# Edge attention on a graph: the query-window loads move from SyncE's queue, four at a time, to ScalarE's queue, one in each step

## The chip, the cores and the metric

One core of a Trainium2 chip runs the whole program. The metric is device time of one execution in microseconds, the median of several runs. Engines are named as in the profile: PE (TensorE matmul), PEld (TensorE weight load), DVE (VectorE), ACT (ScalarE), POOL (GpSimd), SP (SyncE). A name with a q behind it (ACTq, SPq, POOLq) is that engine's sequencer, which issues transfers.

## The reference

A graph attention layer with 12,500 nodes, 412,500 edges sorted by destination, and 96 features in 8 heads of 12, then a residual and a layer norm:

```python
Q, K, V = x @ Wq + bq, x @ Wk + bk, x @ Wv + bv          # per node, 8 heads x 12
E = edge_attr @ We + be                                   # per edge
score = exp(clip((K[src] * Q[dst] / sqrt(12) * E).sum(-1), -5, 5))   # per edge and head
h = segment_sum(V[src] * score, dst) / (segment_sum(score, dst) + 1e-6)
out = layernorm(x + h)
```

## The kernel before

A first stage (to about 150 us) writes two tables to DRAM: `kv_table` (K and V of a node side by side, float32) and `q_table` (the scaled query, split in three bfloat16 parts, three rows to a node). Then the edges are worked off in 806 chunks of 512 edges. Because edges are sorted by destination, a chunk's destinations lie in a window of 32 nodes that starts at the chunk's least destination (`base_tab`). A last stage transposes the sums back, divides, adds the residual and normalizes.

What each engine does with chunk c:

- POOL issues four indirect gathers (L555), 128 edges each, that bring K and V of the source nodes into one of 8 slots of `kv` (`kv_mem` in the profile). It may refill a slot once the messages of the chunk eight before are made (`msg_ready`).
- ACT, four chunks ahead, builds a one-hot matrix of the destinations: `away` (L795) and `ohT` (L798), from `dst_b`, which holds the chunk's destinations copied to 102 partitions. Its step s begins with the Exp of the scores of chunk s-1 (L790). ACT's queue also issues the loads of `dst_b` for four chunks at a time (L379, in each fourth step) and the edge attributes of eight chunks at a time (L363, three transfers, in each eighth step).
- PE, also up to four chunks ahead, multiplies edge attributes by We (L669) and picks each edge's query out of the 106 rows of `q_win` by the one-hot matrix (L673); five chunks behind, it sums messages by destination (L679).
- DVE's step c waits for the landing of chunk c's gathers, then runs L953 (K times query), L956 (times E), L960 (message of chunk c-1), L966, L972 (transpose of edge attributes of chunk c+4), L975 (clip, which releases ACT's Exp), and, as the first work of the next step, L938 (one-hot for the sums) and L950 (adds sums to the accumulator). L960 and L938 read two operands from SBUF; L953 and L956 read one from SBUF and one from PSUM.

`q_win` has 8 slots, one to a chunk. SP fills the first 8, and then, in `half_round`, waits until PE has finished step s-5, and issues the loads of the four chunks s to s+3 one behind the other:

```python
sp.wait_ge(pe_step, s - HALF)
...
load_queries(h * HALF + k, base)
```

Loops are unrolled: 16 steps to a round on POOL, ACT and DVE, 8 on SP. The addresses (`base`) of a round are read from `base_tab` into registers at its head (`load_bases`).

After its loop SP loads rows of x for the residual (`load_res`), the first four batches as soon as SP gets there and `score_ready` is at least 1.

Of the kernel before, what the change touches and what calls it, by code (L numbers as in the profile page):

```python
# [19 lines left out]
PARTS = 3  # L20
SUM_LAG = 5
DEPTH = 4
# [5 lines left out]
SEL_READ = 106  # L28
SEL_LOAD = 102
RING = 8  # L30
HALF = RING // 2
EA_RING = 16
EA_GROUP = 8
EA_AHEAD = 12
IDX_RING = 16
# [14 lines left out]
def run_steps(engine, step, chunks, lag, round_values=None, lead=0, unroll=RING, ahead=0):  # L50

    rounds = (chunks - 1 - ahead) // unroll
    for s in range(-lead, unroll):
        step(s, s % unroll, None)
    with engine.Fori(1, rounds) as i:
        values = [None] * unroll if round_values is None else round_values(i)
        for u in range(unroll):
            step(i * unroll + u, u, values[u])
    for s in range(rounds * unroll, chunks + lag):
        step(s, s % unroll, None)  # L60
# [17 lines left out]
def gnn_kernel(nc, x, src, dst, edge_attr, Wq, bq, Wk, bk, We, be, Wv, bv, out):  # L78
    N, D = x.shape
# [4 lines left out]
    C = (E + CHUNK - 1) // CHUNK  # L84
# [15 lines left out]
    q_dram = nc.dram_tensor("q_table", (N_PAD * PARTS, D), BF16)  # L100
# [4 lines left out]
    with ExitStack() as ctx:  # L105
        def sb(name, shape, dt=F32):
            return ctx.enter_context(nc.sbuf_tensor(name, shape, dt))

        def sem(name):
            return ctx.enter_context(nc.semaphore(name))  # L110
# [41 lines left out]
        base_tab = sb("base_tab", [1, C], I32)  # L152
# [8 lines left out]
        q_win = sb("q_win", [SEL_READ, RING, D], BF16)  # L161
# [75 lines left out]
        dst_b_in = [sem(f"dst_b_in{i}") for i in range(2)]  # L237
        q_win_in = [sem(f"q_win_in{i}") for i in range(RING)]
        src_copied = sem("src_copied")
        loads_allowed = sem("loads_allowed")  # L240
        slots_taken = sem("slots_taken")
        kv_in = [sem(f"kv_in{i}") for i in range(RING)]
        pe_step = sem("pe_step")
# [56 lines left out]
        def landed_half(engine, c, u):  # L300

            if isinstance(c, int):
                engine.wait_ge(dst_b_in[u // HALF], 16 * (c // RING + 1))
            else:
                engine.wait_ge(dst_b_in[u // HALF], (c - u) * (16 // RING) + 16)
# [10 lines left out]
        def load_bases(engine, first):  # L316

            return nc.values_load_multi_w_load_instructions(
                base_tab[0:1, bass.ds(first, RING)], engines=(engine.engine,), min_val=0, max_val=N - 1,
                skip_runtime_bounds_check_because=IN_TAB)[1]  # L320
# [35 lines left out]
        def load_edges(engine, s, g):  # L356

            count = min(EA_GROUP, C - s) if isinstance(s, int) else EA_GROUP
            whole = count - 1 if isinstance(s, int) and s + count == C else count
            parts = [(s * CHUNK, g * EA_GROUP, whole)] + ([(E - CHUNK, g * EA_GROUP + whole, 1)] if whole < count else [])  # L360
            for edge, slot, chunks in parts:
                for k in range(0, D, SQ):
                    engine.dma_start(ea[k:k + SQ, slot:slot + chunks, :].rearrange("i c (b f) -> i (c b) f", f=SQ),  # L363
                                     edge_attr[bass.ds(edge, chunks * CHUNK), k:k + SQ].rearrange(
                                         "(b i) f -> i b f", i=SQ)).then_inc(ea_in[g], 16)
# [9 lines left out]
        def load_destinations(engine, s, h):  # L375

            count = min(HALF, C - s) if isinstance(s, int) else HALF

            engine.dma_start(dst_b[:, h * HALF:h * HALF + count, :], dst16_dram[bass.ds(s * CHUNK, count * CHUNK)].rearrange(  # L379
                "(a c r) -> a c r", a=1, c=count).to_broadcast((SEL_LOAD, count, CHUNK))).then_inc(dst_b_in[h], 16)  # L380

        def load_x(engine, b, h):
            for lo, hi in NODE_PARTS:
                engine.dma_start(x_in[lo:hi, h, :, :], x_t[lo:hi, bass.ds(b * BATCH, BATCH), :]).then_inc(x_in_landed[h], 16)
# [4 lines left out]
        def _(sp):  # L389
            def node_batch(b, u):  # L390
                if not isinstance(b, int) or 4 <= b < BATCHES:
                    sp.wait_ge(x_turned, b - 3)
                    load_x(sp, b, u)
                if not isinstance(b, int) or b >= 3:
                    m, um = b - 3, (u - 3) % 4
                    sp.wait_ge(kv_evac, (m + 1) * 2)
                    for lo, hi in NODE_PARTS:
                        sp.dma_start(kv_t[lo:hi, bass.ds(m * BATCH, BATCH), :], kv_out[lo:hi, um, :, :]).then_inc(kv_stored[um], 16)  # L398

            for b in range(4):  # L400
                load_x(sp, b, b)
# [3 lines left out]
            sp.dma_start(q_dram[N * PARTS:N_PAD * PARTS, :].rearrange("(n k) d -> n (k d)", k=PARTS), pad_rows[:, :]).then_inc(pad_stored, 16)  # L405
            run_batches(sp, node_batch, BATCHES, 3)

            def load_queries(u, base):

                sp.dma_start(q_win[:, u, :], q_dram[bass.ds(base * PARTS, SEL_READ), :]).then_inc(q_win_in[u], 16)  # L410

            def half_round(s, h, bases):

                sp.wait_ge(pe_step, s - HALF)
                sp.sem_inc(loads_allowed, 1)
                for k in range(min(HALF, C - s) if isinstance(s, int) else HALF):
                    base = sp.value_load(base_tab[0:1, bass.ds(s + k, 1)], min_val=0, max_val=N - 1) if bases is None else bases[k]
                    load_queries(h * HALF + k, base)


            sp.wait_ge(src_turned, NJ)
            sp.wait_ge(dst16_stored, 32)
# [12 lines left out]
            wait_all(sp, q_stored)  # L435
            first_bases = load_bases(sp, 0)
            for u in range(RING):
                load_queries(u, first_bases[u])
            for g in range(1, EA_RING // EA_GROUP):
                load_edges(sp, g * EA_GROUP, g)  # L440
            rounds = (C - 1) // RING
            with sp.Fori(1, rounds) as i:
                bases = load_bases(sp, i * RING)
                for h in range(2):
                    half_round(i * RING + h * HALF, h, bases[h * HALF:(h + 1) * HALF])
            for s in range(rounds * RING, C, HALF):
                half_round(s, s // HALF % 2, None)
            sp.wait_ge(most_ready, 1)

            def first_edge_of(c):  # L450
# [281 lines left out]
        def _(act):  # L732
# [21 lines left out]
            def copy_sources(s, u):  # L754

                count = max(0, min(IDX_GROUP, C - s)) if isinstance(s, int) else IDX_GROUP
                if count > 0:
                    nc.scalar.copy(src_idx[:, u:u + count, :], src_tab[:, bass.ds(s * G, count * G)].rearrange(
                        "p (c g) -> p c g", g=G)).then_inc(src_copied, count)
# [22 lines left out]

            act.wait_ge(node_id_ready, 1)

            def step(s, u, _):

                m, t, w = s - 1, s + DEPTH, (u + DEPTH) % RING
                if not isinstance(s, int) or 0 <= m < C:
                    act.wait_ge(score_ready, m + 1)
                    nc.scalar.activation(msg[:, (u - 1) % MSG_RING, :, D:DZ],  # L790
                                         score[:, (u - 1) % 2, :].rearrange("p (g h) -> p g h", g=G), ACT.Exp).then_inc(exp_done, 1)
                if not isinstance(s, int) or t < C:
                    if w % HALF == 0:
                        landed_half(act, t, w)
                    nc.scalar.activation(away[:, u % 2, :], dst_b[0:SEL, w, :], ACT.Abs,  # L795
                                         bias=minus_id[:, bass.ds(t, 1)]).then_inc(away_done, 1)
                    act.wait_ge(away_done, t + 1)
                    nc.scalar.activation(ohT[:, w, :], away[:, u % 2, :], ACT.Relu, bias=1.0, scale=-1.0).then_inc(ohT_built, 1)  # L798
                    if w % HALF == HALF - 1 and (not isinstance(t, int) or t + HALF + 1 < C):
                        load_destinations(act, t + HALF + 1, w // HALF)  # L800

                if u % IDX_GROUP == 0 and (not isinstance(s, int) or s >= 0):
                    copy_sources(s + IDX_AHEAD, (u + IDX_AHEAD) % IDX_RING)

                if u % EA_GROUP == EA_AHEAD % EA_GROUP and (not isinstance(s, int) or 0 <= s and s + EA_AHEAD < C):
                    load_edges(act, s + EA_AHEAD, (u + EA_AHEAD) % EA_RING // EA_GROUP)

            run_steps(act, step, C, 1, lead=DEPTH, unroll=IDX_RING, ahead=EA_AHEAD + EA_GROUP)

            def further(c, extra):  # L810
                taken(act, f_score_ready)
# [284 lines left out]
```

## Time and profile before

| | |
|---|---|
| median of 3 runs | 4397.27 us (4393.96 to 4403.11) |
| profiled execution | 4387.04 us |
| its span | 4385.2 us, so 1.8 us lie around it |
| busy share of the span | PE 70%, PEld 68%, DVE 58%, ACT 30%, POOL 75% |
| chain that ended last, by engine | POOL 67%, issue 22%, DMA 4%, DVE 3% |
| bytes moved by the DMA engines | 612.47 MB, 140 GB/s over the span |
| query-window loads | 806 of 19.9 KB, on SP's queue |
| edge-attribute loads | 294 of 512.0 KB on ACT's queue, 6 on SP's |
| residual rows of x, on SP's queue | 25 loads of 168.0 KB and 25 of 19.5 KB |
| granted TensorE clock, mean | 0.508 |

The busy shares alone do not say what bounds the kernel; the chain does: it follows the work that ended last back to what released it, step by step. "issue" in it is time in which an engine waited for nothing that the profile shows.

### The profile page before, as it was taken

Reading aid. Unit: us, or ns where it says so; the run is one execution under the profiler, and the core shown is the slowest. Engines: PE = TensorE matmul, PEld = TensorE weight load, DVE = VectorE, ACT = ScalarE, POOL = GpSimd, SP = SyncE. Lnnn points to the kernel's source line nnn. Section 1 sums busy time; section 2 is a strip of 40 time slices with the busy share of each in tenths; the row PEclk is TensorE's granted clock in tenths of the full one; section 3 lists DMA queues with packets and bytes.
Section 4 is the critical chain, followed back from the end, with each engine's and each line's share of the span. In section 5 each row is a group of like instructions: output and inputs, shape, how many; then the busy total and the mean of one; then the engine's idle time right before and its main releaser. Section 6 shows DMA issues by size and latency. Waiting matters only on the chain.

```text
span 4385.2 us, 59928 instructions
## 1 busy us (share of the span) xinstructions
PE 3067.6 (70%) x16776; PEld 2970.2 (68%) x16777; DVE 2558.0 (58%) x6851; ACT 1327.3 (30%) x2885; POOL 3270.5 (75%) x3332
## 2 busy tenths in 40 slices
PE   6777667676676776776766767767767667767674
PEld 6776666666666676676666666766667666666664
DVE  2666556555555555555555555555655555556556
ACT  4432223222222222232232322222222323222224
POOL 4577777777777777777777777777777777777775
PEclk8555555555555555555555555555555555555555
DMA  7775665666656656656666566566666665665653
GB/s 218 169 151 130 143 137 133 142 135 138 141 130 142 140 131 144 140 131 142 136 136 141 130 141 142 129 145 136 134 142 137 136 141 131 143 141 132 142 129 106
DMA packets 1527181, 612.47 MB, mean 140 GB/s; under 512 B 1387303, under 2 KB 1448306, under 8 KB 1526923
## 3 DMA queue, kind: packets, MB, share of 16 engines
q0 software_dynamic: 155616, 321.69, 29.6%
q10 hardware_dynamic: 1240182, 238.81, 29.1%
q1 hardware_dynamic: 131355, 51.67, 4.8%
q8 instruction: 9, 0.15, 0.0%
q14 instruction: 19, 0.16, 0.0%
HBM read 589.46 MB, written 22.46 MB: 140 GB/s over the span
## 4 chain that ended last, share of the span: by engine, by line
POOL 67%; issue 22%; DMA 4%; DVE 3%; POOLq 1%; SPq 1%; ACT 1%; PE 1%; ACTq 0%; DVEq 0%
POOL kv_mem L555 67%; DMA kv_mem<-kv_table,src_idx 3%; DMA kv_mem<-in_x_dram 1%; DMA q_table<-ea_mem 1%; DVE kqe L956 1%; DVE kqe L953 1%; DVE msg_mem L960 0%; ACTq L363 0%; DVE y_stats L1055 0%; POOLq L47 0%; PE bank L615 0%; DVE raw_score L966 0%; POOLq L553 0%; SPq L398 0%; ACT away L795 0%
## 5 line engine op out<-in xcount | busy, mean ns | idle before, releaser
L555 POOL DMA_INDIRECT kv_mem<-kv_table,src_idx x3224 | 3203.9, 994 | 1066.9 <-issue 969.9
L669 PE MATMUL bank<-w_e,eaT 97*128 97x96 f32 x6448 | 1625.2, 434 | 1222.1 <-DVE eaT L972 1219.7
L669 PEld LDWEIGHTS bank<-w_e,eaT 97*128 97x128 f32 x6448 | 1445.1, 329 | 1299.1 <-DVE eaT L972 1290.0
L953 DVE TENSOR_TENSOR kqe<-kv_mem,bank 128x384 f32<-128x384 f32 x806 | 444.1, 551 | 1449.2 <-DMA kv_mem<-kv_table,src_idx 1440.8
L679 PE MATMUL bank<-oh,msg_mem 128*104 128x32 f32 x6448 | 1258.3, 359 | 11.3 <-DVE msg_mem L960 11.3
L679 PEld LDWEIGHTS bank<-oh,msg_mem 128*104 128x104 f32 x6448 | 1211.2, 293 | 11.9 <-DVE msg_mem L960 11.9
L790 ACT ACTIVATE msg_mem<-score 128x32 f32<-128x32 f32 x806 | 184.7, 229 | 2931.3 <-DVE score L975 2195.4
L795 ACT ACTIVATE away<-dst_b,minus_id 96x512 bf16<-96x512 int16 x806 | 570.9, 708 | 0.0
L972 DVE STREAM_TRANSPOSE eaT<-ea_mem 96x512 f32<-96x512 f32 x806 | 561.6, 697 | 0.0
L798 ACT ACTIVATE ohT<-away 96x512 bf16<-96x512 bf16 x806 | 507.3, 629 | 25.4
L960 DVE TENSOR_TENSOR msg_mem<-kv_mem,msg_mem 128x384 f32<-128x384 f32 x806 | 447.2, 555 | 28.2 <-ACT msg_mem L790 28.2
L956 DVE TENSOR_TENSOR kqe<-kqe,bank 128x384 f32<-128x384 f32 x806 | 446.1, 554 | 27.8
L966 DVE TENSOR_REDUCE raw_score<-kqe 128x32 f32<-128x384 f32 x806 | 438.9, 544 | 0.0
L673 PE MATMUL bank<-q_win,ohT 96*128 96x96 bf16 x3224 | 425.3, 283 | 6.4 <-DMA q_win<-q_table 6.4
L673 PEld LDWEIGHTS bank<-q_win,ohT 96*128 96x128 bf16 x3224 | 414.6, 161 | 14.2 <-DMA q_win<-q_table 6.6
L938 DVE TENSOR_TENSOR oh<-iota,rel 128x128 f32<-128x128 f32 x806 | 225.4, 280 | 188.8 <-issue 181.3
L950 DVE TENSOR_TENSOR accT<-bank,accT 104x32 f32 x806 | 154.3, 191 | 31.8 <-issue 16.1
L975 DVE TENSOR_SCALAR score<-raw_score 128x32 f32<-128x32 f32 x806 | 125.9, 156 | 0.1
L641 PE MATMUL bank<-w_kvq,accT 97*125 97x96 f32 x200 | 37.5, 374 | 17.9 <-DVE msg_mem L912 17.2
L578 POOL TENSOR_TENSOR kv_mem<-kv_mem,spare 125x384 f32<-125x384 f32 x25 | 25.0, 1000 | 33.2 <-DVE kv_mem L1049 33.1
L641 PEld LDWEIGHTS bank<-w_kvq,accT 97*125 97x125 f32 x200 | 36.2, 284 | 19.3 <-DVE msg_mem L912 18.1
L725 PE MATMUL bank<-ident,accT 104*125 104x104 f32 x100 | 30.6, 464 | 25.6 <-DVE kv_mem L1049 22.4
(90 smaller groups left out, 474.6 us busy)
## 6 DMA issues: line engine op xcount, KB each, us to landing
ea_mem<-in_edge_attr_dram ACTq DMA_DIRECT2D x294, 512.0 KB
dst_b<-dst_by_chunk ACTq DMA_DIRECT2D x199, 408.0 KB
kv_mem<-kv_table,src_idx POOLq DMA_INDIRECT x3224
q_win<-q_table SPq DMA_DIRECT2D x806, 19.9 KB
kv_table<-kv_mem SPq DMA_DIRECT2D x25, 336.0 KB
q_table<-ea_mem SPq DMA_DIRECT2D x25, 252.0 KB
kv_mem<-in_x_dram SPq DMA_DIRECT2D x25, 168.0 KB
spare<-in_x_dram SPq DMA_DIRECT2D x25, 168.0 KB
```

Of the source, the lines that this page charges most:

```text
L555: pool.indirect_dma_start(kv[:, slot, g, :], None, kv_dram[:, :], bass.IndirectOffsetOnAxis(ap=src_idx[:, u, g:g + 1], axis=0)).then_inc(k ...
L669: nc.tensor.matmul(e_ps[v][:, g * D:(g + 1) * D], eaT[:, v, g * P:(g + 1) * P], w_e[:, :], start=True, stop=True)
L673: last = nc.tensor.matmul(q_ps[v][:, g * D:(g + 1) * D], ohT[:, u, g * P:(g + 1) * P], q_win[0:SEL, u, :], start=(g == 0), stop=(g == G - ...
L679: last = nc.tensor.matmul(sum_ps[v], msg[:, w, g, :], oh[:, w % DEPTH, g, :], start=(g == 0), stop=(g == G - 1), skip_group_check=True)
L795: nc.scalar.activation(away[:, u % 2, :], dst_b[0:SEL, w, :], ACT.Abs, bias=minus_id[:, bass.ds(t, 1)]).then_inc(away_done, 1)
L798: nc.scalar.activation(ohT[:, w, :], away[:, u % 2, :], ACT.Relu, bias=1.0, scale=-1.0).then_inc(ohT_built, 1)
L938: nc.vector.tensor_tensor(oh[:, um % DEPTH, :, :], iota[:, 0:WIN].unsqueeze(1).to_broadcast((P, G, WIN)), rel[:, bass.ds(m * G, G)].unsque ...
L953: nc.vector.tensor_tensor(kqe[:, :, :], kv[:, ua, :, 0:D], q_ps[v][:, 0:G * D].rearrange("p (g d) -> p g d", g=G), ALU.mult).then_inc(kq_d ...
L956: nc.vector.tensor_tensor(kqe[:, :, :], kqe[:, :, :], e_ps[v].rearrange("p (g d) -> p g d", g=G), ALU.mult).then_inc(kqe_done, 1)
L960: nc.vector.tensor_tensor(msg[:, um % MSG_RING, :, 0:D].rearrange("p g (h d) -> p g h d", d=HD), kv[:, um, :, D:2 * D].rearrange("p g (h d ...
L966: nc.vector.tensor_reduce(raw_score[:, :], kqe[:, :, :].rearrange("p g (h d) -> p (g h) d", d=HD), AX_X, ALU.add).then_inc(heads_summed, 1)
L972: nc.vector.transpose(eaT[0:D, v, :], ea[:, w, :]).then_inc(ea_turned, 1)
```

## The change

SP's loop over half rounds goes, and with it the semaphore `loads_allowed`. In each of its steps s from 1 on ACT issues one query load, that of chunk s+7, between `away` and `ohT`, into the slot that chunk s-1 has left; it needs no wait of its own, since the Exp before it has waited for chunk s-1's scores. ACT reads 16 window bases into registers at the head of each round (one at a time in the steps before and after the loop). SP goes on to `load_res` right after the first loads.

```diff
-        loads_allowed = sem("loads_allowed")
...
+        def load_queries(engine, u, base):
+
+            engine.dma_start(q_win[:, u, :], q_dram[bass.ds(base * PARTS, SEL_READ), :]).then_inc(q_win_in[u], 16)
+
...
-            def half_round(s, h, bases):
-
-                sp.wait_ge(pe_step, s - HALF)
-                sp.sem_inc(loads_allowed, 1)
-                for k in range(min(HALF, C - s) if isinstance(s, int) else HALF):
-                    base = sp.value_load(base_tab[0:1, bass.ds(s + k, 1)], min_val=0, max_val=N - 1) if bases is None else bases[k]
-                    load_queries(h * HALF + k, base)
-
...
             for u in range(RING):
-                load_queries(u, first_bases[u])
+                load_queries(sp, u, first_bases[u])
             for g in range(1, EA_RING // EA_GROUP):
                 load_edges(sp, g * EA_GROUP, g)
-            rounds = (C - 1) // RING
-            with sp.Fori(1, rounds) as i:
-                bases = load_bases(sp, i * RING)
-                for h in range(2):
-                    half_round(i * RING + h * HALF, h, bases[h * HALF:(h + 1) * HALF])
-            for s in range(rounds * RING, C, HALF):
-                half_round(s, s // HALF % 2, None)
             sp.wait_ge(most_ready, 1)
...
-            def step(s, u, _):
-
-                m, t, w = s - 1, s + DEPTH, (u + DEPTH) % RING
+            def step(s, u, base):
+
+                m, t, w, r = s - 1, s + DEPTH, (u + DEPTH) % RING, s + RING - 1
...
                                          bias=minus_id[:, bass.ds(t, 1)]).then_inc(away_done, 1)
+                    if not isinstance(s, int) or m >= 0 and r < C:
+                        if base is None:
+                            base = act.value_load(base_tab[0:1, bass.ds(r, 1)], min_val=0, max_val=N - 1)
+                        load_queries(act, (u - 1) % RING, base)
                     act.wait_ge(away_done, t + 1)
...
-            run_steps(act, step, C, 1, lead=DEPTH, unroll=IDX_RING, ahead=EA_AHEAD + EA_GROUP)
+            run_steps(act, step, C, 1, lambda i: [base for k in range(2) for base in load_bases(act, i * EA_RING + (k + 1) * RING - 1)],
+                      lead=DEPTH, unroll=IDX_RING, ahead=EA_AHEAD + EA_GROUP)
```

ACT's instructions in a plain step inside its loop (the second of a round), before; an ISA or REGISTER_ALU row works out an address:

```order
L790 ACTIVATE msg_mem<-score 128x4x8
L795 ISA
L795 ACTIVATE away<-dst_b,minus_id 96x512
L797 REGISTER_ALU
L798 ACTIVATE ohT<-away 96x512
```

The same step in the changed kernel, where lines are numbered 12 to 16 lower:

```order
L774 ACTIVATE msg_mem<-score 128x4x8
L779 ISA
L779 ACTIVATE away<-dst_b,minus_id 96x512
L383 ISA
L383 DMA q_win<-q_table 106x96
L785 REGISTER_ALU
L786 ACTIVATE ohT<-away 96x512
```

Two rows have come in between `away` and `ohT`, an address and the load. At the head of ACT's round the changed kernel reads the bases (L317) before the first Exp:

```order
L378 DMA dst_b<-dst_by_chunk 102x2048
L55 UNCONDITIONAL_BRANCH
L55 ISA
L317 TENSOR_LOAD base_tab
L317 ISA
L317 TENSOR_LOAD base_tab
L774 ACTIVATE msg_mem<-score 128x4x8
```

Before, the Exp followed the branch and one ISA row. On SP, just ahead of the chunk loop, before:

```order
L410 DMA q_win<-q_table 106x96
L363 DMA ea_mem<-in_edge_attr_dram 32x128x32 x3
L442 UNCONDITIONAL_BRANCH
L442 ISA
L318 TENSOR_LOAD base_tab
L414 REGISTER_ALU
L410 ISA
```

and in the changed kernel:

```order
L383 ISA
L383 DMA q_win<-q_table 106x96
L362 DMA ea_mem<-in_edge_attr_dram 32x128x32 x3
L455 DMA spare<-in_x_dram 112x384
L455 DMA spare<-in_x_dram 13x384
```

The loop with the query loads is gone from SP, and the first residual rows (`spare`, four batches) follow the edge attributes at once.

## Rows read from the trace of the kernel before

**Rows 1.** Page, costliest groups: count | busy us, mean ns | idle before, what ended it.

```profile
L555 POOL DMA_INDIRECT kv_mem<-kv_table,src_idx x3224 | 3203.9, 994 | 1066.9 <-issue 969.9
```

**Rows 2.** Waits of the span: us in total, times, longest us.

```profile
DVE kqe L953 <- DMA kv_mem<-kv_table,src_idx: 1440.8, 553, 6.1
...
DVE oh L938 <- issue: 181.3, 46, 4.0
...
POOL kv_mem L555 <- DVE msg_mem L960: 43.0, 30, 28.7
...
PEld bank L673 <- DMA q_win<-q_table: 6.6, 1, 6.6
```

**Rows 3.** The gather's line alone: duration ns min/median/max, first and last start.

```profile
L555 POOL DMA_INDIRECT kv_mem<-kv_table,src_idx x3224: 949/953/1698, 89.5 to 4308.7; - x190
```

**Rows 4.** Timeline, 1970 to 1977 us: start us, duration us, instruction [idle before].

```profile
1970.82 1.03 POOL L555 DMA_INDIRECT kv_mem<-kv_table,src_idx  x1 [0.30 <-issue]
...
1971.74 0.63 ACT L798 ACTIVATE ohT<-away 96x512 bf16<-96x512 bf16 x1
1971.88 0.29 ACTq L379 DMA_DIRECT2D dst_b<-dst_by_chunk  x1
...
1973.53 0.55 DVE L953 TENSOR_TENSOR kqe<-kv_mem,bank 128x384 f32<-128x384 f32 x1 [2.38 <-DMA kv_mem<-kv_table,src_idx]
...
1974.59 0.55 DVE L960 TENSOR_TENSOR msg_mem<-kv_mem,msg_mem 128x384 f32<-128x384 f32 x1
1974.67 1.30 POOL L555 DMA_INDIRECT kv_mem<-kv_table,src_idx  x1 [0.30 <-issue]
...
1976.20 0.28 DVE L938 TENSOR_TENSOR oh<-iota,rel 128x128 f32<-128x128 f32 x1
1976.27 1.03 POOL L555 DMA_INDIRECT kv_mem<-kv_table,src_idx  x1 [0.30 <-issue]
1976.31 0.23 ACT L790 ACTIVATE msg_mem<-score 128x32 f32<-128x32 f32 x1 [3.95 <-DVE score L975]
...
1976.49 0.72 ACT L795 ACTIVATE away<-dst_b,minus_id 96x512 bf16<-96x512 int16 x1
```

**Rows 5.** Timeline, 4163 to 4168 us, where query loads meet a landing.

```profile
4163.27 0.95 POOL L555 DMA_INDIRECT kv_mem<-kv_table,src_idx  x1 [0.30 <-issue]
...
4163.89 2.15 SPq L410 DMA_DIRECT2D q_win<-q_table  x4
...
4166.16 0.55 DVE L953 TENSOR_TENSOR kqe<-kv_mem,bank 128x384 f32<-128x384 f32 x1 [0.34 <-DMA kv_mem<-kv_table,src_idx]
...
4167.04 0.95 POOL L555 DMA_INDIRECT kv_mem<-kv_table,src_idx  x1 [0.30 <-issue]
4167.22 0.55 DVE L960 TENSOR_TENSOR msg_mem<-kv_mem,msg_mem 128x384 f32<-128x384 f32 x1
```

**Rows 6.** Timeline: the first and the last of 203 quick landings.

```profile
303.68 1.10 POOL L555 DMA_INDIRECT kv_mem<-kv_table,src_idx  x1 [0.31 <-issue]
...
305.13 0.23 ACT L790 ACTIVATE msg_mem<-score 128x32 f32<-128x32 f32 x1 [1.48 <-DVE score L975]
...
306.49 0.55 DVE L953 TENSOR_TENSOR kqe<-kv_mem,bank 128x384 f32<-128x384 f32 x1 [1.06 <-DMA kv_mem<-kv_table,src_idx]
...
4303.23 1.03 POOL L555 DMA_INDIRECT kv_mem<-kv_table,src_idx  x1 [0.30 <-issue]
...
4305.95 0.55 DVE L953 TENSOR_TENSOR kqe<-kv_mem,bank 128x384 f32<-128x384 f32 x1 [1.77 <-DMA kv_mem<-kv_table,src_idx]
```

**Rows 7.** The query loads' line: issue duration ns min/median/max.

```profile
L410 SPq DMA_DIRECT2D q_win<-q_table x806: 237/248/5027, 149.7 to 4269.0; - x162
```

**Rows 8.** Timeline, 1980 to 1988 us, while edge attributes are loading.

```profile
1980.21 2.22 SPq L410 DMA_DIRECT2D q_win<-q_table  x4
1981.71 1.04 POOL L555 DMA_INDIRECT kv_mem<-kv_table,src_idx  x1 [0.30 <-issue]
...
1987.19 0.56 DVE L953 TENSOR_TENSOR kqe<-kv_mem,bank 128x384 f32<-128x384 f32 x1 [5.14 <-DMA kv_mem<-kv_table,src_idx]
```

More of the change, by code:

```diff
@@ L406, in _ @@
             run_batches(sp, node_batch, BATCHES, 3)
-            def load_queries(u, base):
-                sp.dma_start(q_win[:, u, :], q_dram[bass.ds(base * PARTS, SEL_READ), :]).then_inc(q_win_in[u], 16)
-            def half_round(s, h, bases):
-                sp.wait_ge(pe_step, s - HALF)
-                sp.sem_inc(loads_allowed, 1)
-                for k in range(min(HALF, C - s) if isinstance(s, int) else HALF):
-                    base = sp.value_load(base_tab[0:1, bass.ds(s + k, 1)], min_val=0, max_val=N - 1) if bases is None else bases[k]
-                    load_queries(h * HALF + k, base)
             sp.wait_ge(src_turned, NJ)
```

## The prediction

> **What bounds the kernel now.** I read the chain first: 67% of the span is POOL in its gathers and 22% "issue", nearly all of it between those gathers. Then the groups: 3224 gathers are busy 3203.9 us, and the 1066.9 us of idle time before them are 969.9 us of "issue" [rows 1]. In the waits, POOL waits for a free slot 43.0 us in all, 28.7 of them once, at the start [rows 2]. So POOL runs its four gathers a chunk back to back; DVE waits for their landing 553 times [rows 2], ACT is busy 30%. A gather has a floor: 953 ns in the median [rows 3], with 0.30 us before the next [rows 4]. Four of them make 5.0 us, 806 chunks some 4040 us. What is above the floor is 3203.9 - 3224 x 0.953 = 131 us, 3% of the time. Unless POOL is made to wait, the change can only move this part.
>
> What makes a gather long is seen in the timeline, DVE and POOL side by side [rows 4]. L960 starts at 1974.59; the gather that begins at 1974.67, in the midst of it, takes 1.30 us. L938 starts at 1976.20; the gather of 1976.27 takes 1.03. Against 0.953 that is 0.35 and 0.08 us. A gather that has already begun when L960 starts loses nothing: 4167.04 before 4167.22, 0.95 us [rows 5]. So the cost hangs on where L960 falls between two starts of POOL, and this on the landing, since L960 follows L953 by 1.06 us. I call "landing" the time from the end of a chunk's fourth gather to L953. In rows 4 it is 1973.53 - 1971.85 = 1.68 us: L960 comes 2.74 us after that end, and POOL's third next start 0.30 + 2 x 1.255 = 2.81 after it. A landing of 1.7 us is thus the bad one, and 0.1 to 0.2 us more is enough to miss the start.
>
> I counted this over the whole timeline. Of the 553 landings that DVE waited for, 203 take 1.60 to 1.85 us (the first and last in [rows 6], 1.71 and 1.69), and POOL's next four gathers take 0.346 us above the floor on average: 70.3 us in all. Another 71 take 1.85 to 2.65 us: 0.008 on average. The 25 from there to 3.0 cost 3.6 us, the 253 longer ones 5.1 us, and the 253 chunks for which DVE did not wait 47 us.
>
> The Trainium skill says of this, in GPSIMD Engine Reference, Specifications, that GpSimd shares its SBUF interfaces with VectorE and contends with instructions that have two SBUF inputs. The two that hurt here are of that kind; but the rows narrow it to the moment at which a gather begins. By the rule alone every L960 would cost, wherever it falls, and a shifted landing would be worth 0 us.
>
> **What is removed, added and moved.**
>
> *Issue work on ACT.* A load is 0.248 us of issuing [rows 7], 806 times 200 us. It stands behind `away`, which runs 0.70 us before `ohT` may start, and the sequencer goes on while ACT works: the `dst_b` load is issued at 1971.88, 0.14 us after `ohT` began [rows 4]. So 0 us on ACT's path. Without that cover ACT's step would grow from 1.6 to 1.9 us against POOL's 5.0: still nothing. The reading of 16 bases at a round's head stops DVE for up to 4.0 us, 46 times [rows 2]; ACT's will run beside it, while ACT waits for DVE's scores: 0. Behind the edge attributes a load may be held up in issuing (the longest here took 5.0 us [rows 7]); `ohT` is then late by that, but is built four chunks ahead: 0.
>
> *Lateness of the rows.* PE waited for a query load once, 6.6 us, the first [rows 2]. A load is now issued seven steps ahead, and PE reads four ahead of DVE, which leaves some three steps or 15 us: 0.
>
> *Startup.* Of POOL's 43.0 us of waits 28.7 are the first; 28 more are the ordinary 0.30, so one of about 5.8 us is left: ACT held by its first edge loads while slots run out. ACT now has a register load and an issue ahead of these, and 4 x 187.5 KB of residual rows enter at that time. Below: 0; above: the wait doubles with some more, +9. I take +3.
>
> *The meeting of query loads and landings* is the main term. When SP's burst is issued 0.33 us before the end of the fourth gather (4163.89 against 4164.22), the landing takes 1.94 us and the next gathers 0.95 [rows 5]. I found ten such landings outside other loads; nine cost nothing. They are lost now: +3.5. In the changed kernel each step has a load, issued about 0.2 us after the Exp starts (Exp at 1976.31, `away` in hand by 1976.49 [rows 4]). For chunk 4 of that round this is 1976.51, 0.79 before the fourth gather's end at 1977.30: early enough to delay the landing. For the first of the 203 it is 305.33, against an end at 304.78 [rows 6]: 0.55 too late, the gather has mostly landed. Counted over all: 62 early (they cost 17.5 us now), 140 late by 0.3 to 0.55 (52.8 us). So -17.5, if all else keeps its place. Bounds: 0, if the issue comes 0.3 us later than I think; -70, if all are shifted.
>
> *The burst that goes.* While edge attributes load, SP's four loads stand in the same engines: issued at 1980.21, they take 2.22 us to issue, and chunk 5's landing takes 1987.19 - 1982.75 = 4.44 us [rows 8]. Without them the landings of the four or five chunks behind each edge load will come earlier, by up to 2 us; what that is worth is a matter of where L960 then falls. I cannot give its sign: 0, with the rivals as bounds.
>
> Sum: +3 + 3.5 - 17.5 = -11 us. The profiled execution would go from 4387 to 4376; the median of the runs is 10 us above that execution, so 4397 - 11 = **4386 us**, 0.25% less. About 0.2% (9 us) is what a measurement can tell from no change.
>
> **The rivals.**
>
> *A, the landings fall well.* With the burst gone, DVE is not thrown behind by edge loads, the 253 chunks without a wait become waited-for ones, and these, one period of 5.0 us apart, get their query load in time. Most of the 47 us go as well, say 35: 4386 - 35 = 4351. For it: two thirds of all landings are waited for already. Against it: a late landing behind `dst_b` still puts the next load too late.
>
> *B, slower: the late landings become quick ones.* The 253 landings over 3.0 us cost 5.1 us now because they are late. If half of them, 126, come at 1.7 us, they cost 126 x 0.346 = 44 us: 4386 + 41 = 4427. It decides from some 60 of them on (60 x 0.346 = 21 us, from 4386 to 4407). For it: 4.44 us less 2 or more comes near 1.7. Against it: a load meets them on the way.
>
> *C, nothing.* POOL's pace is its own, transfers are hidden either way: 4397. In the waits POOL is never held by `q_win`. The Trainium skill speaks for it in DMA: Bandwidth & Descriptors, Issuing engines are not separate DMA queues: whoever issues, the same 16 engines serve, and only the issuing time is saved. By that rule the sum is 0, since nobody waits for SP's issuing. Against C stands rows 5: when a load is issued matters to the landing.
>
> *D.* ACT, stopped by its own queue behind edge loads, holds DVE until POOL runs out of slots. There are seven chunks or 35 us of slack, and stops of 8 us: +20 at most.
>
> **How the numbers follow.** My forecast, 4386 (4377 to 4396), has 0.35, A 0.22, B 0.23, C 0.15, D 0.05. Faster by over 0.2% is below 4388.5: A and two thirds of the forecast, 0.45. Slower is above 4406: B, D, with a little of C, 0.29. Within: 0.26. The range goes to near A and B, 4345 to 4427, and leaves out the worse halves of each.
>
> **What would show it.** Right: the gather's count and median as before, its busy time 10 to 20 us less, POOL's waits for slots under 50 us; SP without waits for `pe_step`; no waits of PE for `q_win`; landings of 1.8 to 2.0 us where now 1.7 stand. Burst gone: landings behind edge loads shorter than 4.4 us. Wrong: if busy time rises (B) or falls by over 40 us (A), it was the landings behind the edge loads that decided; if POOL waits for messages in every round, ACT's queue (D).

## The result and the profile after

The changed kernel takes 4405.8 us (median of 27 runs, 4395.7 to 4418.6), the kernel before, run beside it, 4395.4 (28 runs, one of them, of 9043.9 us, not in the ratio): ratio 1.0020, 95% interval 1.0014 to 1.0027. It is 9 to 10 us slower where 11 us less were forecast. The profiled execution has a span of 4404.4 us, 19.2 more than before. Only some 10 of these are the change by the medians: the kernel before's profiled execution, at 4387.0 us, was 8 us under its own median, the changed one's, at 4406.2, was at its median.

Two lines of its page (busy us, mean ns | idle before, what ended it). Line numbers are 11 to 16 lower now: the gather L555 is L539, L953 is L942, L960 is L949, L938 is L927, `ohT` is L786.

```profile
L539 POOL DMA_INDIRECT kv_mem<-kv_table,src_idx x3224 | 3225.2, 1000 | 1064.1 <-issue 960.9
...
L786 ACT ACTIVATE ohT<-away 96x512 bf16<-96x512 bf16 x806 | 507.3, 629 | 311.8 <-issue 276.1
```

Beside [rows 1], the gathers are busy 21.3 us longer and idle 2.8 us less: that is the difference of the two spans, within 1 us. The second line shows that ACT now stands 276 us in front of `ohT`. Whether anybody is late by that, the waits tell (us in total, times, longest):

```profile
DVE kqe L942 <- DMA kv_mem<-kv_table,src_idx: 1438.4, 619, 6.2
...
ACT ohT L786 <- issue: 276.1, 99, 3.5
...
PE bank L653 <- ACT ohT L786: 65.2, 42, 2.3
POOL kv_mem L539 <- DVE msg_mem L949: 49.9, 54, 27.7
...
PEld bank L657 <- DMA q_win<-q_table: 6.5, 1, 6.5
```

PE waits for `ohT` 65 us, which no listed wait showed before, but POOL waits for messages only 6.9 us more than in [rows 2], in 24 more waits; 24 ordinary ones of 0.30 us would be 7.2. PE waits for a query row once, as before. DVE waits for landings 619 times instead of 553, in the same total: in more of the chunks it is ready before the landing. The queue's own line, from the trace (issue duration ns min/median/max, first and last):

```profile
L383 ACTq DMA_DIRECT2D q_win<-q_table x798: 244/245/3980, 158.2 to 4291.5; - x200
```

The timeline shows where POOL loses (start us, duration us). It is steps 13, 14 and 15 of a round, behind an edge load:

```profile
1944.97 0.34 ACTq L362 DMA_DIRECT2D ea_mem<-in_edge_attr_dram  x1
...
1945.47 6.14 ACTq L362 DMA_DIRECT2D ea_mem<-in_edge_attr_dram  x2
...
1948.20 0.95 POOL L539 DMA_INDIRECT kv_mem<-kv_table,src_idx  x1 [0.30 <-issue]
...
1951.92 3.39 ACTq L383 DMA_DIRECT2D q_win<-q_table  x1
...
1953.08 0.55 DVE L942 TENSOR_TENSOR kqe<-kv_mem,bank 128x384 f32<-128x384 f32 x1 [3.59 <-DMA kv_mem<-kv_table,src_idx]
1953.24 0.96 POOL L539 DMA_INDIRECT kv_mem<-kv_table,src_idx  x1 [0.30 <-issue]
...
1957.90 0.56 DVE L942 TENSOR_TENSOR kqe<-kv_mem,bank 128x384 f32<-128x384 f32 x1 [1.74 <-DMA kv_mem<-kv_table,src_idx]
...
1958.42 0.95 POOL L539 DMA_INDIRECT kv_mem<-kv_table,src_idx  x1 [0.30 <-issue]
...
1961.10 0.56 DVE L942 TENSOR_TENSOR kqe<-kv_mem,bank 128x384 f32<-128x384 f32 x1
...
1962.16 0.55 DVE L949 TENSOR_TENSOR msg_mem<-kv_mem,msg_mem 128x384 f32<-128x384 f32 x1
1962.20 1.33 POOL L539 DMA_INDIRECT kv_mem<-kv_table,src_idx  x1 [0.30 <-issue]
```

Step 13 begins 1953.08 - 1949.15 = 3.93 us after the end of its fourth gather ([rows 8], of the same kind, had 4.44), step 14 after 3.70 and step 15 after 1.73. In step 15 the message product L949 starts 0.04 us before a gather, which takes 1.33 us in place of 0.95. In [rows 8] four query loads stood ahead of that landing, on SP's queue; now one load is issued, 2.77 us after the fourth gather's end, when the edge loads ahead of it in the same queue are out, and it is held 3.39 us in issuing. In step 15 no wait stands beside L942: DVE was busy with step 14 until then, 3.20 us from 1957.90. DVE waits there in 2% of the chunks before and 51% now (steps 7 and 15 together), in steps 1 and 9 in 8% and 18%. So the "landing" of these steps mostly tells when DVE is through with the chunk before, and comes earlier because the landing before it does.

Counted over the whole timeline as in the prediction (what the next chunk's four gathers take above 4 x 0.953 us), by step of the 16-step round, over the 46 and a half rounds in the middle (median landing us / mean cost us, means of the two steps; times are read to 0.01 us, hence the -0.01):

| steps | before | changed | cost, changed less before, in 93 steps |
|---|---|---|---|
| 5, 13 (behind an edge load) | 4.58 / -0.01 | 3.90 / 0.05 | +5 us |
| 6, 14 | 4.91 / 0.03 | 3.50 / 0.16 | +12 |
| 7, 15 | 2.82 / 0.23 | 1.73 / 0.37 | +13 |
| 1, 9 | 2.60 / 0.20 | 1.81 / 0.34 | +13 |
| 4, 12 | 1.71 / 0.32 | 1.98 / 0.13 | -18 |
| 2, 10 | 1.69 / 0.39 | 1.71 / 0.31 | -7 |

The other steps (0, 3, 8, 11) change by under 1 us together. So the steps 4, 12, 2 and 10 gained 25 us, and those that follow each edge load lost 43. The sum is some +17 of the 21.3 us; the rest is near the two ends. This is one execution of each kernel, and their difference is some 9 us above that of the medians; so the single figures are not exact to the us.

The same trace shows directly what the time is made of, by what DVE runs at the moment a gather begins (us above 0.953 each, summed):

| gathers that begin | before | changed |
|---|---|---|
| inside the message product | 102.0 | 112.5 |
| inside the one-hot for the sums | 29.1 | 31.8 |
| elsewhere | 0.3 | 8.4, half of it in the first 200 us |

### The profile page after: what moved, and what is told of

Same layout as the page of the kernel before. It is cut to its first block, busy times and chain, and to the rows that moved or that the text cites. A ratio compares the mean times of both kernels' runs of the same rounds, so it can differ in the third digit from the quotient of the medians.

```text
span 4404.4 us, 59352 instructions
## 1 busy us (share of the span) xinstructions
PE 3089.1 (70%) x16776; PEld 2975.3 (68%) x16777; DVE 2569.3 (58%) x6851; ACT 1325.3 (30%) x2885; POOL 3292.0 (75%) x3332
## 4 chain that ended last, share of the span: by engine, by line
POOL 64%; issue 21%; DMA 6%; DVE 4%; ACTq 2%; ACT 1%; POOLq 1%; SPq 1%; PE 1%; DVEq 0%
POOL kv_mem L539 64%; DMA kv_mem<-kv_table,src_idx 4%; ACTq L362 2%; DVE kqe L945 1%; DVE msg_mem L949 1%; DVE kqe L942 1%; DMA kv_mem<-in_x_dram 1%; DMA q_table<-ea_mem 1%; PE bank L599 0%; DVE raw_score L955 0%; DVE y_stats L1044 0%; POOLq L47 0%; ACT away L779 0%; POOLq L537 0%; SPq L401 0%
## 5 line engine op out<-in xcount | busy, mean ns | idle before, releaser
L539 POOL DMA_INDIRECT kv_mem<-kv_table,src_idx x3224 | 3225.2, 1000 | 1064.1 <-issue 960.9
L942 DVE TENSOR_TENSOR kqe<-kv_mem,bank 128x384 f32<-128x384 f32 x806 | 445.2, 552 | 1449.8 <-DMA kv_mem<-kv_table,src_idx 1438.4
L786 ACT ACTIVATE ohT<-away 96x512 bf16<-96x512 bf16 x806 | 507.3, 629 | 311.8 <-issue 276.1
L949 DVE TENSOR_TENSOR msg_mem<-kv_mem,msg_mem 128x384 f32<-128x384 f32 x806 | 447.7, 556 | 35.2 <-ACT msg_mem L774 34.7
L927 DVE TENSOR_TENSOR oh<-iota,rel 128x128 f32<-128x128 f32 x806 | 225.4, 280 | 188.7 <-PE bank L663 102.5
## 6 DMA issues: line engine op xcount, KB each, us to landing
q_win<-q_table ACTq DMA_DIRECT2D x798, 19.9 KB
```

Source lines behind the costliest of these rows:

```text
L539: pool.indirect_dma_start(kv[:, slot, g, :], None, kv_dram[:, :], bass.IndirectOffsetOnAxis(ap=src_idx[:, u, g:g + 1], axis=0)).then_inc(k ...
L927: nc.vector.tensor_tensor(oh[:, um % DEPTH, :, :], iota[:, 0:WIN].unsqueeze(1).to_broadcast((P, G, WIN)), rel[:, bass.ds(m * G, G)].unsque ...
L942: nc.vector.tensor_tensor(kqe[:, :, :], kv[:, ua, :, 0:D], q_ps[v][:, 0:G * D].rearrange("p (g d) -> p g d", g=G), ALU.mult).then_inc(kq_d ...
L949: nc.vector.tensor_tensor(msg[:, um % MSG_RING, :, 0:D].rearrange("p g (h d) -> p g h d", d=HD), kv[:, um, :, D:2 * D].rearrange("p g (h d ...
```

## The experiments

Theory: time is lost only where DVE's instructions with two SBUF operands stand at a gather's start; the change moved landings, by taking SP's burst from beside the edge loads. Rivals: ACT's queue, held behind edge loads, is what costs; or the query traffic and its queue make gathers longer in themselves.

### Is it the collision? The same work in another order, or with one operand elsewhere

`e5_swap_after` and `e6_swap_before` only change DVE's order, the message product behind the head sums, in the changed kernel and in the kernel before. L949's place after the landing moves, all its work and all loads stay:

```diff
+                if scores:
+                    dve.wait_ge(kqe_done, a + 1)
+                    nc.vector.tensor_reduce(raw_score[:, :], kqe[:, :, :].rearrange("p g (h d) -> p (g h) d", d=HD),
+                                            AX_X, ALU.add).then_inc(heads_summed, 1)
                 if messages:
                     dve.wait_ge(exp_done, m + 1)
...
-                if scores:
-                    dve.wait_ge(kqe_done, a + 1)
...
```

> Changed kernel, DVE's message product (L949) moved behind the head sums (L955), so it starts 0.47 us later after a landing. Landing theory: a landing of 1.7 us puts it 3.2 us behind the fourth gather's end, between POOL's starts at 2.81 and 4.07, so the class of 1.60 to 1.85 us costs under 0.08 us a landing where it cost 0.30; others (2.0 to 2.5 us) become the bad ones; gathers busy 3130 to 3200 us, 4310 to 4385 us. ACT's queue: no change, 4400 to 4412 us.

> Kernel before with the same move of the message product behind the head sums. Landing theory: the 203 landings at 1.60 to 1.85 us stop to cost 0.35 us each, gathers busy 3120 to 3190 us, 4310 to 4380 us. If the order of DVE's work does not matter to POOL: 4390 to 4402 us.

Measured: 4298.6 us, ratio 0.9791 (0.9775 to 0.9807), and 4306.1, 0.9811 (0.9794 to 0.9828). The gathers of both, then a piece of the first one's timeline:

```profile
L539 POOL DMA_INDIRECT kv_mem<-kv_table,src_idx x3224 | 3116.6, 967 | 1065.9 <-issue 955.2
```

```profile
L555 POOL DMA_INDIRECT kv_mem<-kv_table,src_idx x3224 | 3123.6, 969 | 1064.0 <-issue 964.4
```

```profile
1950.44 0.95 POOL L539 DMA_INDIRECT kv_mem<-kv_table,src_idx  x1 [0.30 <-issue]
1950.52 0.55 DVE L953 TENSOR_TENSOR msg_mem<-kv_mem,msg_mem 128x384 f32<-128x384 f32 x1
...
1951.66 0.28 DVE L927 TENSOR_TENSOR oh<-iota,rel 128x128 f32<-128x128 f32 x1
1951.70 1.07 POOL L539 DMA_INDIRECT kv_mem<-kv_table,src_idx  x1 [0.30 <-issue]
```

The product (L953 here) now starts 0.08 us behind a gather's start, and that gather is not lengthened; the short one-hot L927 still lengthens another by 0.12. Of 226 landings of 1.60 to 1.85 us each now costs 0.020 us instead of 0.299 (233 of them, 69.6 us, in the changed kernel). A landing is bad only by where the product falls after it. Both gained more than was expected (times under 4310 us, gathers under 3130 in e5): the landings of 1.85 to 2.65 us, which were to become the bad ones, cost 0.07 us each in e5. And in this order the changed kernel is the faster one of the two: its four runs lie at 4297 to 4300 us, those of the other at 4303 to 4310. So the same change has one sign with one order of DVE's work and the other with another.

`e3_psum_after` and `e4_psum_before` take the collision away: ACT writes the Exp a second time, into PSUM, DVE keeps the one-hot's comparison row in PSUM, and product and one-hot read one operand there. The product stands behind the head sums too, and waits for the second Exp:

```diff
+                    act.wait_ge(kqe_done, s + 1 if not isinstance(s, int) else min(s + 1, C))
+                    nc.scalar.activation(exp_ps[u % DEPTH], score[:, (u - 1) % 2, :], ACT.Exp).then_inc(exp_copied, 1)
...
-                    nc.vector.tensor_tensor(oh[:, um % DEPTH, :, :], iota[:, 0:WIN].unsqueeze(1).to_broadcast((P, G, WIN)),
+                    nc.vector.tensor_tensor(oh[:, um % DEPTH, :, :], iota_ps[v].unsqueeze(1).to_broadcast((P, G, WIN)),
...
-                                            msg[:, um % MSG_RING, :, D:DZ].unsqueeze(3).to_broadcast((P, G, HEADS, HD)),
+                                            exp_ps[v].rearrange("p (g h) -> p g h", g=G).unsqueeze(3).to_broadcast((P, G, HEADS, HD)),
```

> Changed kernel with the collision taken away: ACT writes the Exp a second time into PSUM and DVE's message product reads it there (behind the head sums), and the comparison for the one-hot (L927) reads its ramp from PSUM, so neither has two operands in SBUF. Landing theory: no gather is lengthened any more, busy 3072 to 3095 us at a mean of 953 to 960 ns, time 4255 to 4290 us, and kernel before and after are equal to 0.2% in this form. If gathers are lengthened by something else (transfers, ACT's queue): busy 3190 us or more, 4390 us or more.

> Kernel before with the same two operands read from PSUM. Landing theory: gathers at their floor, busy 3072 to 3095 us, 4255 to 4290 us, within 0.2% of the changed kernel in the same form, since only the collision lets the place of the query loads reach POOL. If ACT's queue or PE's waits cost by themselves, the changed kernel in this form is still slower by 5 us or more.

Measured: 4256.5 us, 0.9702 (0.9686 to 0.9719), and 4255.6, 0.9699 (0.9683 to 0.9715). The page of the first, then a piece of its timeline:

```profile
L543 POOL DMA_INDIRECT kv_mem<-kv_table,src_idx x3224 | 3073.2, 953 | 1065.4 <-issue 966.5
...
L792 ACT ACTIVATE ohT<-away 96x512 bf16<-96x512 bf16 x806 | 507.5, 630 | 300.6 <-issue 261.1
```

```profile
1942.89 0.55 DVE L962 TENSOR_TENSOR msg_mem<-kv_mem,bank 128x384 f32<-128x384 f32 x1
1943.02 0.95 POOL L543 DMA_INDIRECT kv_mem<-kv_table,src_idx  x1 [0.30 <-issue]
...
1944.04 0.28 DVE L936 TENSOR_TENSOR oh<-bank,rel 128x128 f32<-128x128 f32 x1
...
1944.27 0.96 POOL L543 DMA_INDIRECT kv_mem<-kv_table,src_idx  x1 [0.30 <-issue]
```

and the page of the second:

```profile
L559 POOL DMA_INDIRECT kv_mem<-kv_table,src_idx x3224 | 3072.9, 953 | 1063.7 <-issue 975.3
...
L804 ACT ACTIVATE ohT<-away 96x512 bf16<-96x512 bf16 x806 | 507.4, 630 | 25.4
```

Gathers begin inside both instructions and take their floor. The mean is 953 ns in both kernels, all of the 131 us (before) and 153 us (changed) above the floor are gone, and the change is worth nothing any more (0.9702 against 0.9699), though ACT stands 301 us in front of `ohT` in one and 25 in the other. PE even waits for `ohT` 195 us in the first. So, in this form, without the collision nothing is left of the difference, and ACT's queue costs nothing by itself. These two beat both kernels, by 3%; the product stands behind the head sums here too, which alone gave 2%.

### Which part of the change moves the landings: queue, burst, or moment?

`e1_sp_step`: one load a step, on SP's queue, when ACT's would be ready. `e2_act_half`: on ACT's queue, but four loads at once in each fourth step.

```diff
+                for k in range(RING):
+                    sp.wait_ge(score_ready, i * RING + (k + 1 - RING))
+                    load_queries(sp, k, bases[k])
```

```diff
+                    if u % HALF == 0 and (not isinstance(s, int) or s >= HALF):
+                        for k in range(HALF):
...
+                                load_queries(act, (u + HALF + k) % RING, base)
```

> Query loads one a step, seven ahead, as in the changed kernel, but issued by SP as soon as the scores of the chunk whose slot they take are made; ACT issues none. Landing theory (the loss comes from where DVE's message product falls against the starts of POOL's gathers, once SP's burst of four is gone from the edge loads): timing as in the changed kernel, so 4395 to 4415 us, POOL's gathers busy 3210 to 3235 us, ACT's idle time before ohT back near 25 us without gain. Rival, ACT's queue (the loss comes from loads that hold ACT behind edge attributes, ohT late by 276 us in all): with the loads off ACT 4385 to 4397 us, gathers 3195 to 3207 us.

> Query loads on ACT's queue, but four in every fourth step, four to seven chunks ahead. Landing theory: the burst is back, two of four bursts come just ahead of an edge load, so landings behind edge loads move again; gathers busy 3190 to 3230 us, 4380 to 4412 us, and the time follows the gathers' busy time one to one. ACT's queue as the cause: ACT is held as much or more, 4403 us or above with PE waiting for ohT 65 us or more.

Measured: 4391.3 us, 1.0000 (0.9990 to 1.0011), and 4414.6, 1.0050 (1.0035 to 1.0065). From the page of each:

```profile
L548 POOL DMA_INDIRECT kv_mem<-kv_table,src_idx x3224 | 3211.2, 996 | 1063.7 <-issue 955.6
```

```profile
L539 POOL DMA_INDIRECT kv_mem<-kv_table,src_idx x3224 | 3234.0, 1003 | 1064.4 <-issue 967.0
...
L788 ACT ACTIVATE ohT<-away 96x512 bf16<-96x512 bf16 x806 | 507.4, 630 | 479.8 <-issue 460.7
```

From the second one's waits, and a piece of its timeline in step 4:

```profile
PE bank L653 <- ACT ohT L788: 11.3, 6, 2.9
```

```profile
1987.45 1.85 ACTq L383 DMA_DIRECT2D q_win<-q_table  x4
...
1989.67 0.34 ACTq L362 DMA_DIRECT2D ea_mem<-in_edge_attr_dram  x1
...
1991.11 0.95 POOL L539 DMA_INDIRECT kv_mem<-kv_table,src_idx  x1 [0.30 <-issue]
```

Neither time is where the theory had it. `e1_sp_step` is in the range of its rival (4385 to 4397), with gathers at the foot of the theory's range; `e2_act_half` is over the theory's 4412 us, and 4403 or more was the rival's, but PE waits for `ohT` 11.3 us in it and not 65 or more, though ACT is held longest. What they do show is that the time follows the gathers: span less gathers is 1178.7 and 1178.8 us, in the changed kernel 1179.2. Four loads at once on ACT's queue don't keep the landings late behind an edge load (steps 5 and 13: 3.6 us); they are issued ahead of it, 2.2 us here, and 4.6 us before the fourth gather of step 5 ends (1991.11 + 0.95 = 1992.06). So four loads at once are not enough, nor is a single one among the edge load's transfers (`e1_sp_step`, 3.89 us); SP's burst in [rows 8] went out among the edge load's transfers and just before that gather's end. Which of these two counts was not tested apart. And steps 4 and 12 tell the gain: with a load in each step, from either queue, their landings are 1.98 to 2.12 us and cost 0.12 to 0.13; without one in each step (`e2_act_half`, and before) 1.71, at 0.28 and 0.32.

`e7_idle_bursts` tests the loss by itself. The changed kernel stays whole, and SP loads the same windows a second time, in half rings as before, into a buffer that nobody reads:

```diff
+            def idle_half(h, bases):
+                for k in range(HALF):
+                    sp.dma_start(q_idle[:, h * HALF + k, :], q_dram[bass.ds(bases[h * HALF + k] * PARTS, SEL_READ), :]).then_inc(q_idle_in[h], 16)
...
+                    taken(sp, q_idle_in[h], 16 * HALF)
+                    sp.wait_ge(pe_step, i * RING + h * HALF - HALF)
+                    idle_half(h, bases)
```

`e8_load_behind` moves ACT's load behind `ohT`, some 0.7 us later in the step:

```diff
+                    act.wait_ge(away_done, t + 1)
+                    nc.scalar.activation(ohT[:, w, :], away[:, u % 2, :], ACT.Relu, bias=1.0, scale=-1.0).then_inc(ohT_built, 1)
                     if not isinstance(s, int) or m >= 0 and r < C:
...
                         load_queries(act, (u - 1) % RING, base)
-                    act.wait_ge(away_done, t + 1)
-                    nc.scalar.activation(ohT[:, w, :], away[:, u % 2, :], ACT.Relu, bias=1.0, scale=-1.0).then_inc(ohT_built, 1)
```

> The changed kernel, with SP's bursts put back beside it: once PE has finished step s-5, SP loads the four windows of chunks s to s+3 a second time, into a buffer that nobody reads. ACT's own load in each step stays. Theory (the change cost time because SP's burst no longer stands beside the edge loads, and the landings behind these came 1 us earlier): the landings of steps 5, 6, 8, 13, 14 and 0 of a round go from 3.5-3.9 us (changed) back to 4.4 us or more (before: 4.5 to 4.95), the landings of steps 7 and 15 leave 1.7 us (before 2.8), and their cost falls from 0.44 and 0.29 us to 0.3 or less; steps 4 and 12 keep the 0.12 to 0.14 us that ACT's load gave them, or less. The time is then at or under that of the kernel before: 4375 to 4400 us, against 4405 of the changed kernel. Rival 1 (the load in ACT's queue is itself what costs, by holding ACT): 4405 or more, landings as in the changed kernel. Rival 2 (more traffic, later landings all over, POOL's gathers longer in themselves): median of the gather over 0.96 us, 4420 or more.

> The changed kernel, with ACT's query load moved from in front of the second one-hot instruction to behind it, some 0.7 us later in the step. Theory (only the moment of a load against a landing matters): the load no longer comes ahead of the landing of steps 4 and 12, which go back from 1.96-2.00 us to about 1.70, and their cost from 0.12-0.14 to 0.30 us, 0.17 us in 100 rounds' steps or 17 us more; the other steps keep their landings roughly, so 4415 to 4425 us, with the span less the gathers' busy time still at 1179 us. ACT's idle time in front of its second one-hot instruction (276 us) goes away, since nothing is queued ahead of it but the edge loads. Rival (ACT's queue holding the one-hot costs time): faster than the changed kernel, by up to 10 us, 4395 to 4400.

Measured: 4371.8 us, 0.9974 (0.9965 to 0.9983), and 4404.3, 1.0045 (1.0031 to 1.0058), beside 4382.0 of the kernel before on the same chip. The first is 10 us faster than the kernel before and, by the ratios, 0.46% or 20 us faster than the changed kernel, for doing 800 needless loads more; the changed kernel itself was not run on that chip. Its page, a wait, and steps 13 to 15 of a round:

```profile
L557 POOL DMA_INDIRECT kv_mem<-kv_table,src_idx x3224 | 3185.0, 988 | 1070.8 <-issue 964.0
...
L804 ACT ACTIVATE ohT<-away 96x512 bf16<-96x512 bf16 x806 | 507.4, 629 | 384.3 <-issue 347.0
```

```profile
PE bank L671 <- ACT ohT L804: 184.9, 98, 5.1
```

```profile
1438.94 8.38 ACTq L364 DMA_DIRECT2D ea_mem<-in_edge_attr_dram  x2
...
1441.08 2.48 SPq L437 DMA_DIRECT2D q_idle<-q_table  x4
...
1441.40 1.03 POOL L557 DMA_INDIRECT kv_mem<-kv_table,src_idx  x1 [0.30 <-issue]
...
1447.17 0.55 DVE L960 TENSOR_TENSOR kqe<-kv_mem,bank 128x384 f32<-128x384 f32 x1 [5.43 <-DMA kv_mem<-kv_table,src_idx]
...
1451.54 0.95 POOL L557 DMA_INDIRECT kv_mem<-kv_table,src_idx  x1 [0.31 <-issue]
...
1455.31 0.95 POOL L557 DMA_INDIRECT kv_mem<-kv_table,src_idx  x1 [0.30 <-issue]
1455.52 0.56 DVE L960 TENSOR_TENSOR kqe<-kv_mem,bank 128x384 f32<-128x384 f32 x1 [1.35 <-DMA kv_mem<-kv_table,src_idx]
```

With the burst beside the edge load step 13 lands 1447.17 - 1442.43 = 4.74 us after its fourth gather, and step 15 1455.52 - 1452.49 = 3.03, where the changed kernel's rows had 3.93 and 1.73. ACT's idle time in front of `ohT` grows to 347 us, and PE's wait for it to 185, while the time falls, which ends the first rival; 800 loads more leave the gather's median at 953 ns, as in [rows 3], which ends the second. Not all landings went back as expected: those of steps 6 and 14 stay at 4.21 and that of step 8 at 4.32, under 4.4. Over all rounds, each column one profiled execution (the kernel before took 4382 to 4395 us on the chips concerned, so times are compared by the ratios):

| median landing us / cost us | before | changed | e1 | e2 | e7 | e8 |
|---|---|---|---|---|---|---|
| steps 5, 13 | 4.58 / -0.01 | 3.90 / 0.05 | 3.89 / 0.02 | 3.61 / 0.01 | 4.64 / 0.03 | 4.06 / 0.01 |
| steps 6, 14 | 4.91 / 0.03 | 3.50 / 0.16 | 4.05 / 0.14 | 3.47 / 0.17 | 4.21 / 0.06 | 3.39 / 0.13 |
| steps 7, 15 | 2.82 / 0.23 | 1.73 / 0.37 | 2.08 / 0.27 | 1.73 / 0.29 | 2.89 / 0.20 | 1.74 / 0.27 |
| steps 1, 9 | 2.60 / 0.20 | 1.81 / 0.34 | 2.29 / 0.37 | 1.88 / 0.33 | 2.73 / 0.22 | 1.75 / 0.29 |
| steps 4, 12 | 1.71 / 0.32 | 1.98 / 0.13 | 2.12 / 0.12 | 1.71 / 0.28 | 2.04 / 0.12 | 2.01 / 0.13 |
| steps 3, 11 | 2.28 / 0.07 | 2.12 / 0.07 | 2.22 / 0.05 | 2.36 / 0.10 | 2.08 / 0.10 | 1.69 / 0.30 |
| PE waits for `ohT`, us | none | 65 | none | 11 | 185 | none |
| ratio of time | 1 | 1.0020 | 1.0000 | 1.0050 | 0.9974 | 1.0045 |

`e8_load_behind` is a half miss. By the ratios it is 0.25% slower than the changed kernel, the theory's sign and not the rival's, and ACT no longer stands in front of `ohT`. But steps 4 and 12, which were to lose, stayed at 2.01 us. The edit did not put their load later: with step 3's landing earlier and its gathers longer, ACT's step begins 1.0 us earlier against the fourth gather's end, and the load is issued 0.09 us behind that end, where it was 0.37 in the changed kernel (medians). Steps 3 and 11 lost: the `dst_b` load, queued behind the query load, is issued 0.44 us after the end of their fourth gather in place of 0.03, their landings fall from 2.1 to 1.7 us, and the cost is four times as high. The two single profiled executions (busy 3223.0 and 3225.2 us in gathers) don't show the difference of the medians, so where its 11 us lie is not read off in full.

## Why the prediction was wrong, point by point

**What bounds the kernel**: right. Span less the gathers' busy time is 1181.3 us before, 1179.2 changed, and 1178.7 to 1181.3 in e1 to e6 and e8 (1186.2 in e7, whose startup waits are longer); only the lengthening of gathers moved. The Trainium skill (GPSIMD Engine Reference, Specifications) has VectorE instructions with two SBUF inputs contend with GpSimd. e3 and e4 agree with it, since with one operand in PSUM nothing is lost. That it is the start of a gather that decides, the table by that moment and e5 bear out.

**Issue work on ACT, 0 us**: right as a price. ACT's queue is held behind edge loads (276 us in front of `ohT`, PE 65 us), and e3 against e4 shows that four chunks of lead cover it. Rival D falls with it.

**Lateness of the rows, 0**: right, one wait of 6.5 us, the first.

**Startup, +3**: too high. POOL's waits without the first and 52 ordinary ones are 49.9 - 27.7 - 52 x 0.30 = 6.6 us, against 5.9 before by the same sum: +0.7.

**The meeting of loads and landings, -17.5 (and +3.5 for SP's bursts)**: the gain came, -18 us in steps 4 and 12, and -7 in 2 and 10, but for the most part not by early loads. In steps 2 and 10 the load does go out 0.66 and 0.73 us ahead of the fourth gather's end (medians), and the landings stay at 1.70 to 1.71: a single load is no burst of four as in [rows 5]. Still, the 62 chunks there with an early load cost 0.25 us each, the 31 with a later one 0.44. In steps 4 and 12, where the gain is largest, the landing is 2.0 us with the load 0.37 us behind the end, and in e8 with it 0.09 behind. Why these steps and not the others is open; both have the `dst_b` load 5.0 us ahead of them, which the kernel before has too. The +3.5 was not seen by itself. That the size came near is in part luck.

**The burst that goes, 0 us**: this is the step that failed. The prediction saw that landings behind edge loads would come earlier, by up to 2 us, and, not knowing the sign, set 0. They came 0.7 to 1.4 us earlier in steps 5, 6, 13 and 14; DVE was then through with these chunks so much sooner that it began steps 7, 15, 1 and 9 at 1.7 to 1.8 us, and L949 fell on POOL's starts, as in the row of 1962.20. These eight steps cost 43 us more in the trace; putting the burst back is worth 0.46%, 20 us, by the times. So the term is some +20 in place of 0, and -11 + 20 = +9 meets the +10 measured, though other terms were off too, so that the sums meet is in part luck. The sign could have been suspected: before, late landings cost next to nothing ([rows 8] and the class over 3.0 us), so a shift toward 1.7 had little to gain there.

**The rivals**: B's direction came, and its sign, gathers busy longer; its mechanism in the main, but not its form. It foresaw 126 landings falling from over 3.0 to 1.7 us; the class over 3.0 went only from 253 to 232, that of 1.60 to 1.85 from 203 to 233, at the same cost (69.6 us against 70.3), and the loss came in what lies between (2.65 to 3.0: 53 in place of 25, 12.3 us against 3.6), in the long class (11.6 against 5.1), and in chunks without a wait (187 cost 54.6 us, 253 cost 47.2). For A this was the ground: DVE thrown behind less. It held, yet those chunks cost more. C falls as a mechanism although the time is near: the result is two terms against each other, -25 and +43 us in the one pair of traces, and e1, one load a step from SP's queue, is 0.2% faster. It leant on a rule of the Trainium skill (DMA: Bandwidth & Descriptors, Issuing engines are not separate DMA queues), by which the issuing engine changes only the time that issuing costs. Here the measurement differs, 1.0000 against 1.0020: the queue also decides when a load goes out, in the timeline above only when the edge loads ahead of it are out.

## What to carry to other kernels

When the bound is an engine that is lengthened by another's instructions at certain moments, removing traffic is no gain by itself: list for each class of landings what it costs now, and ask into which class each moves. A class that costs nothing can only lose by moving. And it pays more to take the collision away (one operand in PSUM, another order on the other engine: 2% to 3%) than to shift transfers against it (from 0.3% faster to 0.5% slower).

## What the runs showed of the hardware that was not expected

- An indirect gather of 128 rows is 953 ns in all 3224 executions on average once DVE's instructions beside it read one operand from PSUM, though gathers begin inside these too. With two in SBUF a gather that begins inside the product loses the more the earlier it does (changed kernel, means): 0.35 us at 0.05 to 0.10 us behind the product's start, 0.20 at 0.20 to 0.25, 0.01 at 0.40 to 0.45. But the 32 that begin less than 0.03 us behind it lose nothing, as do those that begin before it.
- Four loads of 19.9 KB on a queue of their own, beside edge loads of 512 KB, hold the landings of gathers back by 0.7 us in steps 5 and 13, and with them DVE's start on steps 7 and 15 by 1.2 us (changed against e7), and make the kernel faster.
- In steps 3 and 11, behind a load of 408 KB issued 0.03 us after the last gather's end, the median landing is 2.1 us and more; where it is issued at 0.44 us, behind a query load, it is 1.7 us (e8). Not each one is delayed: of 93 such landings 19 are under 1.85 us before, that of [rows 4] among them, and 92 in e8.
